# A decoder layer on one core: feed-forward weights prepared inside the last batch of cross attention, and its end in halves and pairs

## What was changed

The three weight matrices are loaded in another order (up, down, gate), and their quantising and turning move from behind the last batch into it, in steps at fixed heads and units (`PREPARE_AT`, `SCALE_AT`, `LATE_RIDERS_AT`). The multiplication by the inverse scale moves from VectorE to ScalarE. The maxima of y for batches 0 and 1 are taken inside batches 2 and 3, that of the last batch in halves before the feed-forward block. The softmax of the last round is made for its first two heads during head 15 and for the last two behind it. GpSimd normalises batch 2 before it weighs the values of round 14 instead of after it, and leaves the last head's values to VectorE. The first half of the last context is turned inside heads 13 and 14; the output goes into banks of its own in pairs of tiles, each with one residual addition of 512 columns, and statistics, deviations and normalisation follow in halves. In all rounds the softmax is split in steps between the units of a head.

```diff
+LATE_RIDERS_AT = {"up": [(3, 0), (3, 2)], "down": [(5, 0), (5, 2)], "scale": [(6, 0)], "gate": [(10, 0), (10, 2)],
+                  "cT": [(13, 1), (13, 3), (14, 1), (14, 3)]}
+LATE_RIDER_AT = {at: (kind, i) for kind, places in LATE_RIDERS_AT.items() for i, at in enumerate(places)}
+WEIGHTS = ["gate", "up", "down"]
+TURNED = [(kind, i) for kind in ("up", "down", "scale", "gate") for i in range(RIDERS[kind])]
+SCALED = ["up", "down", "gate"]
+PREPARE_AT = {(LATE - 1, 13, 1): ("reduce", "up", 0), (LATE - 1, 13, 3): ("reduce", "up", 1),
+              (LATE - 1, 14, 3): ("invert", "up", 0), (LATE, 1, 3): ("clip", "up", 0),
+              (LATE, 1, 1): ("reduce", "down", 0), (LATE, 1, 2): ("reduce", "down", 1),
+              (LATE, 2, 0): ("invert", "down", 0), (LATE, 4, 3): ("clip", "down", 0),
+              (LATE, 5, 1): ("reduce", "gate", 0), (LATE, 5, 2): ("reduce", "gate", 1),
+              (LATE, 6, 0): ("invert", "gate", 0), (LATE, 9, 1): ("clip", "gate", 0)}
+SCALE_AT = {"up": [(0, 0), (0, 1), (0, 3), (1, 0), (1, 1), (1, 2)], "down": [(2, 2), (3, 1)],
+            "gate": [(6, 2), (7, 1), (7, 3), (8, 1), (8, 3), (9, 0)]}
+SCALED_AT = {at: (kind, t) for kind, places in SCALE_AT.items() for t, at in enumerate(places)}
+TOP_AT = {(LATE - 1, 5, 1): 0, (LATE, 13, 1): 1}
...
 
+    if b == LATE and (h, u) in LATE_RIDER_AT:
+        kind, i = LATE_RIDER_AT[h, u]
+        return kind, b, i
     kind, i = RIDER_AT.get((h, u), (None, 0))
...
         HEADS_ALL = XB * H
+        LAST = HG // 2
+        turns = [(r, slice(0, HG)) for r in range(ROUNDS - 1)] + [(ROUNDS - 1, slice(0, LAST)), (ROUNDS - 1, slice(LAST, HG))]
...
                       .then_inc(s_raw[n], 16)
 
-            sp.wait_ge(s_prod, UNITS * H * (XB - 1))
-            load_rows(0, "w_gate")
             sp.wait_ge(s_i0b, XB)
             load_rows(1, "w_up")
             sp.wait_ge(s_sam, UNITS * H * (XB - 1))
             sp.wait_ge(s_pieces, XB)
             sp.dma_start(raw[2], dram["w_down"].rearrange("(t p) i -> p t i", p=P)).then_inc(s_raw[2], 16)
+            sp.wait_ge(s_prod, UNITS * H * (XB - 1))
+            load_rows(0, "w_gate")
...
+            def turn_rows(kind, i):
+                n = WEIGHTS.index(kind)
+                pe.wait_ge(s_whq, SCALED.index(kind) + 1)
+                wait_slot(kind, LATE, i)
+                dst = wide_seat(kind, i)
+                for kt in range(KT):
+                    for x in range(IT // 2):
+                        it = IT // 2 * i + x
+                        r = P if it < FULL else TAIL
+                        last = nc.tensor.transpose(dst[:, kt, x * P:x * P + r], whq[n][0:r, it, kt * P:(kt + 1) * P],
+                                                   identb[0:r, 0:r])
+                last.then_inc(s_wht, 1)
+
...
+            def turn_down(i):
+                pe.wait_ge(s_whq, SCALED.index("down") + 1)
+                wait_slot("down", LATE, i)
+                dst = wide_seat("down", i)
+                for t in range(KT):
+                    for x in range(IT // 2):
+                        it = IT // 2 * i + x
+                        for half in range(2 if it == FULL else 1):
+                            rows_ = slice(TAIL * half, TAIL * (half + 1)) if it == FULL else slice(0, P)
+                            cols_ = slice(it * P, INNER) if it == FULL else slice(it * P, (it + 1) * P)
+                            last = nc.tensor.transpose(dst[rows_, t, x * P:(x + 1) * P], whq[2][:, t, cols_], identb[:, :])
+                last.then_inc(s_wht, 1)
...
+            def late_turn(tp):
+                pe.wait_ge(s_c2, NHG * XB)
+                if tp >= 2:
+                    pe.wait_ge(s_c2T, count("cT", LATE, TILE_PAIRS + tp - 2))
+                for t in range(2):
+                    last = nc.tensor.transpose(turn_banks[tp % 2][:, t, :], ctx2[:, 2 * tp + t, (KT - 1) * P:], ident[:, :])
+                last.then_inc(s_c2t, 1)
+
+            def late_out(t, kt):
+                return nc.tensor.matmul(late[t], outT[:, kt, t * P:(t + 1) * P], wo[:, kt, :],
+                                        start=kt == 0, stop=kt == KT - 1)
+
+            def late_project(tp):
+                pe.wait_ge(s_c2T, count("cT", LATE, TILE_PAIRS + tp))
+                if 2 * tp >= len(early):
+                    pe.wait_ge(s_done, RIDERS["out"] * LATE + 1)
+                for t in (2 * tp, 2 * tp + 1):
+                    if t >= len(early):
+                        late_out(t, 0)
+                    last = late_out(t, 1)
+                last.then_inc(s_wo, 1)
...
-            for i in range(TILE_PAIRS):
-                unit("cT", XB - 1, i)
             pe.wait_ge(s_oh, NK * HEADS_ALL)
-            T = nc.tensor
-            for n in range(2):
-                pe.wait_ge(s_whq, n + 1)
-                for kt in range(KT):
-                    for it in range(IT):
-                        r = P if it < FULL else TAIL
-                        last = T.transpose(psum[:, 2 * n + kt, :].bitcast(BF16)[:, it * P:it * P + r],
-                                           whq[n][0:r, it, kt * P:(kt + 1) * P], identb[0:r, 0:r])
-                last.then_inc(s_wht, 1)
-            pe.wait_ge(s_whq, 3)
-            pe.wait_ge(s_whc, 2)
-            for it in range(IT):
-                for t in range(KT):
-                    bank = psum[:, it // 4, :].bitcast(BF16)
-                    cols_ = slice(it % 4 * E + t * P, it % 4 * E + (t + 1) * P)
-                    if it < FULL:
-                        T.transpose(bank[:, cols_], whq[2][:, t, it * P:(it + 1) * P], identb[:, :])
-                    else:
-                        for half in range(2):
-                            T.transpose(bank[TAIL * half:TAIL * (half + 1), cols_], whq[2][:, t, FULL * P:INNER],
-                                        identb[:, :])
-            T.transpose(psum[0:KT, 2, 0:P], hidden.wscale[2][:, :], ident[:, :]).then_inc(s_wht, 1)
-            for i in range(TILE_PAIRS, RIDERS["cT"]):
-                unit("cT", XB - 1, i)
-            for t in range(TT):
-                unit("out", XB - 1, t)
+            pe.wait_ge(s_vc, UNITS * HEADS_ALL)
+            pe.wait_ge(s_c2T, count("cT", LATE, TILE_PAIRS - 1))
+            for t in range(len(early)):
+                late_out(t, 0)
+            late_turn(0)
+            for tp in range(TILE_PAIRS):
+                if tp + 1 < TILE_PAIRS:
+                    late_turn(tp + 1)
+                late_project(tp)
 
...
+            def scale_weights(kind, t):
+                n = WEIGHTS.index(kind)
+                act.wait_ge(s_winv, SCALED.index(kind) + 1)
+                A.activation(raw[n][:, t, :], raw[n][:, t, :], ACT.Identity, bias=magic[:, 0:1],
+                             scale=hidden.winv[n][:, t:t + 1]).then_inc(s_wsc, 1)
 
...
                     A.activation(outT[:, kt, 2 * tp * P:2 * (tp + 1) * P].rearrange("p (t n) -> p t n", n=P),
                                  seat(kind, b, i), ACT.Copy).then_inc(s_c2T, 1)
+                elif kind in ("gate", "up"):
+                    act.wait_ge(s_wht, turned_before(kind, i))
+                    first = IT // 2 * P * i
+                    width = min(INNER - first, IT // 2 * P)
+                    A.activation(hidden.wT[WEIGHTS.index(kind)][:, :, first:first + width], wide_seat(kind, i)[:, :, 0:width],
+                                 ACT.Copy).then_inc(s_whc, 1)
+                elif kind == "down":
+                    act.wait_ge(s_wht, turned_before(kind, i))
+                    A.activation(hidden.downT[:, IT // 2 * i:IT // 2 * (i + 1), :].rearrange("p x (t n) -> p t x n", n=P),
+                                 wide_seat(kind, i).rearrange("p t (x n) -> p t x n", n=P), ACT.Copy).then_inc(s_whc, 1)
+                elif kind == "scale":
+                    act.wait_ge(s_wht, turned_before(kind, i))
+                    A.activation(hidden.dscale[:, :], seat(kind, b, i)[0:KT, 0, :], ACT.Copy).then_inc(s_whc, 1)
+
+            def copy_late(tp):
+                act.wait_ge(s_c2t, count("cT", LATE, TILE_PAIRS + tp))
+                A.activation(outT[:, KT - 1, 2 * tp * P:2 * (tp + 1) * P].rearrange("p (t n) -> p t n", n=P),
+                             turn_banks[tp % 2], ACT.Copy).then_inc(s_c2T, 1)
 
...
-            for i in range(TILE_PAIRS):
-                copy_unit("cT", XB - 1, i)
-            for n in range(2):
-                act.wait_ge(s_wht, n + 1)
-                A.activation(hidden.wT[n][:, :, :], psum[:, 2 * n:2 * n + 2, :].bitcast(BF16)[:, :, 0:INNER], ACT.Copy)\
-                 .then_inc(s_whc, 1)
-            act.wait_ge(s_wht, 3)
-            A.activation(hidden.downT[:, 0:4, :], psum[:, 0, :].bitcast(BF16).rearrange("p (i e) -> p i e", e=E), ACT.Copy)
-            A.activation(hidden.downT[:, 4:IT, :], psum[:, 1, 0:E].bitcast(BF16).rearrange("p (i e) -> p i e", e=E),
-                         ACT.Copy)
```

(190 more changed lines are left out.)

62 lines of the change are left out of this document (40 added, 22 removed).

## The computation

```python
# cross attention: 16 heads of 16, 5 sampled positions a head (biases, offsets and index arithmetic cut)
sk = 0.5 * (w0 * gather(Kh, i0) + w1 * gather(Kh, i1))
sv = 0.5 * (w0 * gather(Vh, i0) + w1 * gather(Vh, i1))
scores = einsum('bhqd,bhqkd->bhqk', Qh / sqrt(HD), sk)
ctx = einsum('bhqk,bhqkd->bhqd', softmax(scores), sv)
x = layernorm(x + ctx.transpose(0, 2, 1, 3).reshape(B, Q, 256) @ Wo.T + bo)
# feed-forward: w_gate, w_up (704, 256), w_down (256, 704)
def weight_quant(w):
    scale = max(abs(w), axis=1, keepdims=True) / 127
    return clip(round(w / scale), -128, 127) * scale
def act_quant(x, clip_factor):
    scale = sigmoid(clip_factor) * max(abs(x)) / 127       # the maximum is that of the whole of x
    return clip(round(x / scale), -128, 127) * scale
xq = act_quant(x, clip_x)
h = act_quant(silu(xq @ weight_quant(w_gate).T) * (xq @ weight_quant(w_up).T), clip_down)
x = layernorm(x + h @ weight_quant(w_down).T)
```

## Where the time went without the edit

| | before |
|---|---|
| time, median of 3 runs | 2134.17 us (2123.59 to 2135.2) |
| profiled execution: its own time, its span | 2131.5 us, 2129.6 us |
| TensorE busy | 1856.8 us (87%) |
| VectorE busy | 1527.3 us (72%) |
| ScalarE busy | 1318.1 us (62%) |
| GpSimd busy | 1502.5 us (71%) |

### Its profile

One profiled execution on the slowest core, in us unless ns is written; L12 is line 12 of the kernel. 1 busy time (PEld: TensorE's weight loads), 2 busy tenths in 40 slices (PEclk: granted clock), 3 DMA queues, 4 the chain that ended last, 5 costly groups with the idle time before them and its releaser, 6 DMA issues. The chain is left out here.

```text
span 2129.6 us, 43322 instructions
## 1 busy us (share of the span) xinstructions
PE 1856.8 (87%) x17259; PEld 1128.9 (53%) x17259; DVE 1527.3 (72%) x2162; ACT 1318.1 (62%) x1802; POOL 1502.5 (71%) x1154
## 2 busy tenths in 40 slices
PE   6889999999999999999999997688898898883575
PEld 3445545555555555555555543666676676662332
DVE  6866867867878867878867853446677777678676
ACT  3556656666666666666666663177877868882466
POOL 0766867877867877867877866169597978646446
PEclk8999999999999999999999999789999999996885
DMA  7022223213222212223212110200000000100002
GB/s 228 23 50 70 61 50 70 52 39 70 53 58 71 51 40 70 53 58 71 53 39 70 40 37 26 67 2 8 3 8 2 3 3 13 35 2 1 3 1 79
DMA packets 57512, 92.40 MB, mean 43 GB/s; under 512 B 25312, under 2 KB 35552, under 8 KB 53344
## 3 DMA queue, kind: packets, MB, share of 16 engines
q1 hardware_dynamic: 48096, 89.36, 16.4%
q10 hardware_dynamic: 9216, 0.27, 0.2%
HBM read 51.33 MB, written 4.46 MB: 26 GB/s over the span
## 5 line engine op out<-in xcount | busy, mean ns | idle before, releaser
L947 POOL TENSOR_TENSOR acc<-acc,probs 128x1024 f32<-128x1024 f32 (+3 forms) x320 | 585.0, 1828 | 104.5 <-ACT probs L650 74.0
L650 ACT ACTIVATE probs<-psum 128x1024 f32<-128x1024 f32 (+3 forms) x384 | 290.6, 812 | 162.8 <-PE psum L501 160.7
L594 ACT ACTIVATE chunks<-psum 128x1024 bf16<-128x1024 f32 x288 | 282.0, 1026 | 123.5 <-PE psum L460 78.0
L1523 ACT ACTIVATE onehot<-psum 128x1024 bf16<-128x1024 f32 x320 | 324.4, 1045 | 0.0
L493 PE MATMUL psum<-operands 64*128 64x512 f32 (+3 forms) x1536 | 308.7, 513 | 17.4 <-ACT chunks L594 16.9
L801 DVE TENSOR_REDUCE lows<-chunks 128x2 f32<-128x1024 bf16 (+1 forms) x224 | 266.8, 1217 | 73.2 <-ACT chunks L594 63.3
L517 PE MATMUL psum<-probs,vals 128*64 128x512 f32 (+3 forms) x1536 | 295.4, 502 | 22.6 <-POOL probs L926 12.1
L1353 PE MATMUL psum<-pieces,onehot 128*128 128x64 bf16 x7680 | 281.0, 197 | 14.7 <-ACT vs L1530 13.3
L1353 PEld LDWEIGHTS psum<-pieces,onehot 128*128 128x128 bf16 x7680 | 262.1, 101 | 48.4 <-issue 24.3
L926 POOL TENSOR_SCALAR_AFFINE_SELECT probs<-probs 128x256 f32<-128x256 f32 x256 | 147.3, 592 | 127.7 <-ACT probs L650 127.7
L1994 POOL TENSOR_TENSOR vs<-vs,wgt 128x1280 f32<-128x1280 f32 x64 | 151.8, 2373 | 108.8 <-DVE wgt L1770 105.3
(11 more groups left out here) (241 smaller groups left out, 3424.3 us busy)
## 6 DMA issues: line engine op xcount, KB each, us to landing
operands<-turned SPq DMA_DIRECT2D x124, 256.0 KB, 5.1
rden<-inverse_rows SPq DMA_DIRECT2D x64, 256.0 KB, 3.9
raw<-in_wqk SPq DMA_DIRECT2D x30, 256.0 KB, 4.3
y<-in_x SPq DMA_DIRECT2D x1, 4096.0 KB, 17.9
wo<-in_wo SPq DMA_DIRECT2D x16, 256.0 KB, 2.6
out<-res SPq DMA_DIRECT2D x16, 256.0 KB, 2.1
raw<-in_wv SPq DMA_DIRECT2D x15, 256.0 KB, 4.4
raw<-in_xT SPq DMA_DIRECT2D x12, 256.0 KB, 4.0
```

The costliest lines, as they stand in the source:

```text
L594: nc.scalar.activation(chunks[k % MBUF][:, :, :], slot("max", n, c)[:, :, :], ACT.Copy, scale=-1.0)\
L650: nc.scalar.activation(probs[u % PBUF][:, :, 0:width], slot("s", n, u)[:, :, 0:width], ACT.Exp, scale=1.0 / D ** 0.5).then_inc(s_exp, 1)
L947: G.tensor_tensor(dst, dst, src, ALU.add).then_inc(s_acc, 1)
L1523: A.activation(onehot[:, n % 2, k, :], bc[m % 2], ACT.Relu).then_inc(s_oh, 1)
```

## Timing with the edit

Change in run time: -0.25%.

The changed kernel takes 2124.74 us (median of 20 runs, 2116.86 to 2132.28) against 2130.7 us before (20 runs, 2123.59 to 2137.64): ratio 0.9975, interval [0.9963, 0.9986], or 5.3 us less by that ratio (the medians alone differ by 6.0). That is 0.25 per cent; the forecast was 2119 us and a gain of 13 to 15 us.

A forecast was written before the change was run, and what follows sets the result against it. The prediction took GpSimd's values, then VectorE's quantising, to hold the 54 us behind the last batch, whose engines were close together. Saving 27 less 14 paid inside batches, some 13 to 15 us off 2134, gave 2119 us, between 2104 and 2134.

The forecast's parts named there:

- The end: Behind the last batch: without the moved quantising, the next stage starts near 1958 instead of 1985.1, about 27 us saved.
- The price inside the batches: Moved work partly fits into engine gaps; it costs 12 us in the last batch and 2 us in the one before.
- a rival: Last batch: VectorE operations stall the two-slot loop and wait for GpSimd; 31 us with ScalarE's 12, giving 2138; slower 0.08.
- Two prices: Inside the batches: ScalarE's 14 scalings some 6 us; VectorE's maxima and clips together about 14 us.
- The copies of turned tiles: ScalarE inside the batch: seven copies some 4.6 us, by the rate of 1408 columns in 1.34 us.

## Review

### Why the prediction was wrong: the end shrank as told, the batch paid half as much again

- **The end: right.** The forecast was that 27 us go from the stretch behind the last batch. The traces have 57.8 us before and 30.9 after, 26.9 less. GpSimd's values no longer hold it, and the quantising is gone from it. What the forecast did not see: the feed-forward block waits at its start for a load that it issues itself, 4.7 us after and 3.5 before in the profiled executions, so moving the last batch's maximum out of it gained nothing and some 1.2 us of the 26.9 were lost again.
- **The price inside the batches: wrong, and this is the step that failed.** The forecast summed durations (ScalarE some 12 us, VectorE some 14, TensorE 4), took part as filling gaps and counted 12 us in the last batch and 2 before it. The measured gain of 5.3 us (ratio 0.9975 [0.9963, 0.9986]) leaves 26.9 - 5.3 = 21.6 us as the net price, where 14 were counted. In the traces the last batch alone grew by 24.3 us, from 116.7 to 141.0, twice the 12 counted, and the batch before it by 1.5, near the 2 counted; the first two batches, where the softmax is taken in steps, became 3.1 us shorter (274.7 before, 271.6 after), which the forecast had at nothing. The step took the moved work as partly free because the engines had gaps, and it kept the granted clock of 0.97; the clock of the batch fell to 0.84.
- **The main cause.** The moved work costs 14.9 us (9 to 21, like the other ranges here an estimate from the intervals of the two ratios compared): with all of it left out the kernel took 2112.93 us (ratio 0.9905 [0.9878, 0.9932]) instead of 2124.74, and the last batch 126.3 us instead of 141.0. All three kinds of it pay. By the times of the runs that leave out one kind alone, ScalarE's scalings give back 10.9 us, VectorE's long steps 12.6 and the turns 7.5, 31 us in all; by the traces of the last two batches and the end 8.9, 6.4 and 7.3, 22.6 us against 17.6 for all. So they overlap, by how much stays open, and the scalings have the firmest share: 9.3 us busy, 10.9 by the time, 10.3 in the last batch.
- **A shown part of it is TensorE's clock.** TensorE was at 1.2 GHz for some 45 us of the changed kernel's last batch, against 7 before and 20 with the moved work left out; one head took 13.2 us with TensorE busy for 12.0, where it took 9.3 before. With 20 to 64 matmuls of constants added per head, where TensorE waits for ScalarE, and all else kept, the time at 1.2 GHz fell to some 11 us, that head took 8.6 us, the batch 132.6 instead of 141.0, and the kernel 2119.92 us (ratio 0.9940 [0.9920, 0.9960]), 7.5 us less with more work (3 to 12). The fillers took out 34 us of low clock and the moved work had brought 25 of the 45, so the clock's share of the 14.9 us is by proportion an estimated 5 to 6 us. The rest is work and waits on ScalarE, VectorE and the two PSUM slots, which no run separates.
- **How the gaps come.** In two ways. Ahead of the head that took 13.2 us, a scaling of 704 columns (0.96 us on ScalarE) stood before the next one-hot matrix, and TensorE stood still for 1.65 us. With VectorE's steps made short that head still took 13.2 us at a granted clock of 0.50; with the scalings left out the gap was 0.84 us and the head took 9.6 at 0.88; without the turns it took 11.5. At the clip of w_gate, where VectorE limits the scaled weights and writes them as bf16, the long step was VectorE's (2.95 us): the product came late, then ScalarE's copy and one-hot matrix, and TensorE stood still for 2.86 us; then the 30 matmuls of a unit took 1.78 us instead of 1.05. The forecast had a rival, 31 us in the last batch for 2138 us in all, by which VectorE's steps stall the loop and wait for GpSimd. Its stall is seen at the clip, but it overshot, it had no fall of the clock, and the head that lost most was lost without VectorE.
- **Two prices were too low.** A scaling of 256 columns took 0.61 us and one of 704 columns 0.97, 9.3 us for the 14, where some 6 were counted beside the rate of a copy out of PSUM (1408 columns in 1.34 us, by which their 4480 columns would be 4.3). The clip of w_gate took 2.95 us beside GpSimd's product and sum, where the same operation took 0.96 and 1.03 in the end of the kernel before. The copies of turned tiles, 4.8 us, were as forecast (4.6).
- **What is left, 21.6 - 14.9 = 6.7 us,** is by these numbers the net price of the rest of the change. With the moved work left out the last batch still took 126.3 us in the trace, 9.6 more than before, 6.6 of it from head 13 on; there stand four context copies and the softmax of two heads, in which an addition of 80 columns took 2.29 us beside GpSimd's product of 2.38. Against it stand the 3.1 us that the first two batches became shorter. This was read from the traces and not tried alone, so its cause stays open.

The Trainium skill has a rule for the long steps (SBUF — State Buffer, Who interferes with whom): a VectorE instruction with two inputs in SBUF, or a `tensor_scalar` in a two-port mode, and a GpSimd instruction that reads SBUF meet on a shared pair of ports under an exclusive lock, so the later one blocks. The traces agree for both kinds: 2.29 us for the addition of 80 columns, where a product of 80 columns took 0.24 elsewhere in the same trace, and 2.95 us for the clip, each begun 0.2 us behind the start of a product on GpSimd and ended behind it. For the clock the Trainium skill (TensorE: Matmul & The Clock Gate, What's actually happening) says that the throttled state is the default and activity releases it. The run with fillers agrees: more matmuls, 11 us at 1.2 GHz instead of 45.

### What to carry to other kernels

Work moved from a stretch where engines are idle into a loop that passes between three engines is not free because each of them has gaps there: the gap belongs to a chain, and here a step of 1 to 3 us on ScalarE or VectorE became a gap of 1.7 to 2.9 us on TensorE. Look at TensorE's gaps behind each place where work is to go, and at the granted clock in stretches as short as a head: a mean of 0.84 over a batch was here a head at 0.50. Before several reasons are added up, leave each out alone and then all together, and compare the stretches of the traces beside the times: here the single shares came to 31 us by the medians of 4 to 6 executions and to 22.6 by the stretches, against 14.9 and 17.6 for the whole. And try the cheapest piece by itself; GpSimd's order alone, five lines, measured the same ratio as the whole change (0.9975), though with an interval of 1.9 to 8.5 us and 1.0 us in its trace.

### What was not expected of the hardware

- Matmuls that compute nothing made the kernel faster, by 7.5 us (3 to 12), and TensorE was at 1.2 GHz for 11 us of the last batch instead of 45.
- ScalarE took 0.61 us for 256 columns with a scale for each partition and a bias from SBUF to SBUF, against 0.39 for its plain copy of 256 columns from PSUM.
- Over the 20 runs of the changed kernel the time goes with the mean granted clock: 2116.86 us at 0.942 and 2130.72 us at 0.935 are near the two ends. The two kernels spread by 14 and 15 us, nearly three times the effect of the change, so one profiled execution of each could not have told its sign.
